# Gram matrices of channel attention by heads on 32 output columns each, keys squared on ScalarE, and a new order of calls

## The chip, the cores and the metric

The kernel runs on the 8 cores of one Trainium2 chip. Each core computes two of the 16 images and exchanges nothing with the others. The time is the device time of the slowest core, in microseconds (us). The engines of a core are TensorE (PE, with its weight loads as PEld), VectorE (DVE), ScalarE (ACT), GpSimd (POOL) and the DMA queues, most of them issued by SyncE (SP).

## The reference

All data are float32. `x` is (16, 96, 64, 64): 96 channels, 4096 tokens for each image.

```python
x = x + channel_attention(_gn(x))      # _gn: group norm, 32 groups of 3 channels
x = x + wkv_mixer(_gn(x))

# channel_attention: 4 heads of hd = 24 channels
qkv = conv1x1(x, w_qkv); qkv = depthwise3x3(qkv, w_dw); q, k, v = split(qkv)
q, k = l2norm over the 4096 tokens of each channel
attn = softmax(einsum('bhcn,bhdn->bhcd', q, k) * temperature)    # 24 x 24 for each head
out = conv1x1(einsum('bhcd,bhdn->bhcn', attn, v), w_proj)

# wkv_mixer: k, v, r = x @ Wk.T, x @ Wv.T, x @ Wr.T; a forward and a backward scan over the tokens
h = sigmoid(r) * 0.5 * (wkv_fwd + wkv_bwd); h = layernorm(h) * g + b; out = h @ Wo.T
```

## The kernel before

Every engine has its own program, a list of calls written out by hand in a fixed order, and semaphores tie the programs together. A call such as `conv(1, 7, 8)` names the image and the pieces. No loop or planner sets the order at run time: what stands first in an engine's list is issued first, and an instruction that waits holds everything behind it on its engine.

**Queries and keys.** `conv(n, i)` computes 1x1 and 3x3 convolution of q and k at once for 128 tokens: seven accumulated matmuls of 128 (or 96) rows by 192 output channels into half of `qk_bank`. Two such blocks are a pair `pr` (16 pairs for an image). For image 0, pairs 8 to 15 are made by DVE instead (`qk_conv`: 1x1 results in padded tiles, nine taps) and put into token rows by PE transposes, `turn`. ACT's `copy_qk` (L1088) copies a pair from PSUM to one of two tiles `qk_sb`, token rows by 2 x 192 channels. `gram(n, pr)` (L598) then multiplies the pair by itself: for each of the two blocks and each of two pairs of heads one matmul with 96 stationary and 96 moving columns. The 96 channels are q and k of two heads, so that the two 96x96 results hold all dot products wanted, and others that are not. `qk_bank`'s two halves alternate, so the conv of pair `pr` needs the copy of pair `pr-2`, and the copy needs the gram of pair `pr-2`.

**Attention.** After the 16th pair, DVE reads the diagonals (`squared_norms`, L1446), ACT inverts the norms (`norms_inverse`), DVE scales the rows (`scale_rows`, L1456), PE transposes them with an identity (`cosines`, L612), DVE applies the other norm and a mask (`logits`, L1464), ACT makes the softmax over 96 columns (`softmax`, L1100), DVE normalises into `attn` (L1481), PE multiplies it with the projection weights (`projection_weights`), and DVE copies the product to `mixT`. `project` applies it to the convolved values, `residual` (L1495) adds to x in `xy`, and `spread_of`, `group_variance2`, `group_norm2` and `weights_kvr` make the second group norm and fold it into the mixer's weights.

**Values.** `value_1x1` on PE and ACT, then nine taps: `value_conv` (L1441) on DVE has seven, each 2.3 us for half an image; ACT has `first_tap` and `side_tap`, the latter added by a DMA that POOL issues (`add_taps`).

**Mixer.** For each image 12 steps of 512 tokens: `keys` and `values` on PE (L679, L696, two or four matmuls at different output rows of one bank), `climb` (running maximum, L1546), `rise_of`, ACT's `weigh` and `invert`, `scan` (L1572), `denominator`, `value_scan` (L1596), `numerator`, `divide`; then `accumulate`, `gated`, `centered`, `variance`, `squares`, `deviations`, `output` and `scale_chunk` for eight chunks.

While DVE works at the mixer of image 0, PE still convolves image 1. At the start, PE runs 24 matmuls on zeros (`warm`, L478) between its first real ones; the first group norm goes `statistics`, `moments_of` (DVE), `group_deviation` (PE, L486), `group_spread` (DVE), `group_variance` (PE, L502), `group_norm` (ACT).

## Time and profile before

| | us |
|---|---|
| median of 3 runs (371.7 to 372.67) | 371.75 |
| profiled execution, its own time | 371.76 |
| its span, slowest core (core 2) | 369.9 |
| spans of the 8 cores | 367.7 to 369.9 |
| PE busy | 346.1 (94%) |
| PE weight loads busy | 212.8 (58%) |
| DVE busy | 328.9 (89%) |
| ACT busy | 237.8 (64%) |
| POOL busy | 35.6 (10%) |

The execution's own time is 1.9 us above the span, which runs from the first to the last instruction. A PE that is shown busy is not necessarily at its peak, since its matmuls are pipelined: how much room a group of matmuls takes is read from when the next group starts, not from the durations. Weight loads overlap matmuls.

### The profile page before, as it was taken

How to read it: one execution, taken by the hardware profiler on the slowest of the kernel's cores; microseconds unless marked ns; L12 is line 12 of the kernel's file. 1: busy time of each engine (PE TensorE's matmuls, PEld its weight loads, DVE VectorE, ACT ScalarE, POOL GpSimd, SP SyncE). 2: the span in 40 equal slices, each digit the busy share in tenths (PEclk: the TensorE clock that was granted, in tenths of full speed). 3: DMA queues.
4: the chain of work that ended last, by engine and by line, in shares of the span. 5: the costliest groups of instructions: out<-in, count | busy, mean ns of one | idle time of the engine just before them, and what ended most of it. 6: DMA issues, size and time to landing. Idle time of an engine off the chain costs nothing. (4 is left out here: it accounts for less than half of the span.)

```text
span 369.9 us, 5159 instructions; the slowest of 8 cores (367.7 to 369.9 us)
## 1 busy us (share of the span) xinstructions
PE 346.1 (94%) x1738; PEld 212.8 (58%) x1738; DVE 328.9 (89%) x458; ACT 237.8 (64%) x396; POOL 35.6 (10%) x81
## 2 busy tenths in 40 slices
PE   7999999999999999999999996999999868869994
PEld 6858989986977676488877871433233221212331
DVE  3649999998998899999999999888899699799983
ACT  1062655525966289697795758476997876755773
POOL 9120100150100001000000000010000000000040
PEclk9999999999999999999999999699999998998999
DMA  7994032065220621429501100036200002312066
GB/s 174 250 242 125 2 93 72 0 127 129 42 46 0 114 57 16 73 62 284 76 0 44 36 23 1 0 42 154 34 6 15 0 4 43 54 38 28 10 69 101
DMA packets 8770, 24.84 MB, mean 67 GB/s; under 512 B 2212, under 2 KB 2436, under 8 KB 8168
## 3 DMA queue, kind: packets, MB, share of 16 engines
q1 hardware_dynamic: 6720, 18.59, 19.9%
q0 software_dynamic: 2016, 5.90, 11.9%
q8 instruction: 14, 0.23, 0.3%
q14 instruction: 12, 0.10, 0.1%
q10 hardware_dynamic: 8, 0.02, 0.0%
HBM read 13.43 MB, written 5.90 MB: 52 GB/s over the span
## 5 line engine op out<-in xcount | busy, mean ns | idle before, releaser
L585 PE MATMUL bank<-w_qk,conv_a 128*128 128x192 f32 x288 | 56.1, 330 | 0.0
L585 PE MATMUL bank<-w_qk,conv_b 128*128 128x192 f32 x288 | 54.6, 326 | 0.0
L585 PEld LDWEIGHTS bank<-w_qk,conv_a 128*128 128x128 f32 x288 | 47.3, 189 | 9.3 <-issue 9.2
L585 PEld LDWEIGHTS bank<-w_qk,conv_b 128*128 128x128 f32 x288 | 48.1, 190 | 0.0
L1088 ACT ACTIVATE qk_sb<-bank 128x384 f32<-128x384 f32 x32 | 15.4, 485 | 34.2 <-PE bank L585 17.5
L1572 DVE TENSOR_TENSOR_SCAN den<-keep_space,den,gain_space 128x512 f32<-128x512 f32 x24 | 30.7, 1280 | 3.6 <-ACT gain_space L1167 2.7
L1546 DVE TENSOR_TENSOR_SCAN top<-derived,top,bank 128x512 f32<-128x512 f32 x24 | 30.7, 1279 | 3.4 <-PE bank L719 1.4
L1441 DVE SCALAR_TENSOR_TENSOR v_conv<-mix_space,vec,v_conv 96x2048 f32<-96x2048 f32 x14 | 32.7, 2339 | 0.1
L1441 DVE SCALAR_TENSOR_TENSOR v_conv<-kv_space,vec,v_conv 96x2048 f32<-96x2048 f32 x14 | 32.7, 2341 | 0.0
L1596 DVE TENSOR_TENSOR_SCAN num<-keep_space,num,gain_space 128x512 f32<-128x512 f32 x24 | 30.8, 1281 | 2.2 <-PE bank L734 1.5
L598 PEld LDWEIGHTS bank<-qk_sb 128*96 128x96 f32 x256 | 24.3, 164 | 6.3 <-ACT qk_sb L1088 3.3
L679 PE MATMUL bank<-xy,w_kvr 96*32 96x512 f32 (+1 forms) x160 | 26.0, 617 | 1.6 <-ACT rise_space L1165 0.9
L696 PE MATMUL bank<-xy,w_kvr 96*32 96x512 f32 (+1 forms) x160 | 25.7, 608 | 1.5 <-ACT kv_space L1133 1.5
L434 POOL DMA_DIRECT2D out_dram<-v_conv x14 | 11.1, 808 | 164.8 <-DVE v_conv L1661 164.8
L598 PE MATMUL bank<-qk_sb 128*96 128x96 f32 x256 | 26.1, 251 | 0.0
L1133 ACT ACTIVATE kv_space<-bank 128x512 f32<-128x512 f32 x24 | 14.1, 588 | 18.4 <-PE bank L696 18.4
L1173 ACT ACTIVATE rise_space<-rise_space 128x512 f32<-128x512 f32 x24 | 14.9, 622 | 14.2 <-DVE rise_space L1582 14.2
L585 PE MATMUL bank<-w_qk,conv_c 96*128 96x192 f32 x96 | 23.5, 325 | 0.0
L1430 DVE SCALAR_TENSOR_TENSOR ring_space<-kv_space,taps_ident,ring_space 128x1024 f32<-128x1024 f32 x16 | 20.3, 1276 | 0.1
L754 PE MATMUL bank<-ring_space,w_all 96*96 96x512 f32 x32 | 17.0, 628 | 3.0 <-ACT ring_space L1186 2.9
L719 PE MATMUL bank<-top,taps_ident 128*128 128x512 f32 x24 | 14.0, 668 | 4.3 <-DVE top L1546 4.3
L748 PE MATMUL bank<-v_conv,w_all 96*96 96x512 f32 x32 | 17.5, 635 | 0.1
(201 smaller groups left out, 650.5 us busy)
## 6 DMA issues: line engine op xcount, KB each, us to landing
xy<-x_dram SPq DMA_DIRECT2D x8, 384.0 KB, 9.4
out_dram<-v_conv POOLq DMA_DIRECT2D x14, 192.0 KB, 3.8
conv_c<-x_dram SPq DMA_DIRECT2D x12, 128.0 KB, 4.7
v_conv<-ring_space POOLq DMA_DIRECT2D x2, 768.0 KB, 9.0
out_dram<-xy SPq DMA_DIRECT2D x1, 1536.0 KB, 8.3
conv_a<-x_dram SPq DMA_DIRECT2D x8, 144.0 KB, 3.1
conv_b<-x_dram SPq DMA_DIRECT2D x8, 144.0 KB, 4.9
out_dram<-xy SPq DMA_DIRECT2D x1, 1152.0 KB, 6.7
```

Of the source, the lines that this page charges most:

```text
L585: ins = mm(acc, rows, weight, start=(b == 0), stop=(b == 6))
L598: ins = mm(gram_bank[0:C, (2 * n + p) * C:(2 * n + p + 1) * C], part, part, start=(pr == 0 and h == 0 and p == 0), stop=(pr == PAIRS - 1 a ...
L679: ins = mm(acc[row:row + size, :], w_kvr[n][:, 0, channel:channel + size], lane_tokens(n, s, reverse), start=True, stop=True)
L696: ins = mm(acc[row:row + size, :], w_kvr[n][:, 1, channel:channel + size], lane_tokens(n, s, reverse), start=True, stop=True)
L748: mm(norm_bank[n][c][0:C, :], center, v_conv[n][:, chunk(n, c)], start=True, stop=True).then_inc(S["centered"], 1)
L754: mm(norm_bank[n][c][0:C, :], average, ring[c % RING], start=True, stop=True).then_inc(S["var"], 1)
L1088: run(qk_sb[pr % 2][:, :, :], qk_bank[pr % 2][:, 0:4 * C].rearrange("p (h o) -> p h o", h=2), ACT.Copy).then_inc(S["qk_sb"], 1)
L1430: STT(acc, src, dw_qk[:, column:column + 1], acc, ALU.mult, ALU.add).then_inc(S["qk_taps"], 1)
L1441: STT(acc, src, dw_v[:, tap:tap + 1], acc, ALU.mult, ALU.add, accum_out=total).then_inc(S["v_conv"], 1)
L1546: SCAN(now, neg_decay[:, p:p + 1].broadcast_to([LANES, L]), k[:, :], edge, ALU.add, ALU.max).then_inc(S["top"], 1)
L1572: SCAN(now, a, b, edge, ALU.mult, ALU.add).then_inc(S["den"], 1)
L1596: SCAN(now, a, b, edge, ALU.mult, ALU.add).then_inc(S["num"], 1)
```

## The change

A pair's gram becomes eight matmuls, four heads for each of the two blocks of 128 tokens. `qk_sb` gets for each head 73 columns: 24 squares of k, 24 k, 24 q and a column of ones that POOL sets once. The stationary side is q and the one (25 columns), the moving side squares, k and q (72 columns), and head h writes to rows 32h to 32h+24 of the gram bank. Row 24 of a head so holds the sums of the squared keys. ACT makes the squares in a second instruction for each pair. The attention works on tiles of 128 rows and 24 columns: `key_norms` copies the sums of squares to the head's 32 rows with four small matmuls by a one-hot, `scale_rows`, `cosines` and the mask go, the softmax is one instruction, and `attn` is written by four instructions of 24x24. `projection_weights` is one matmul. `own_columns` on DVE makes once the tile that picks the diagonal.

```diff
-        qk_sb = [sb(f"qk_sb{s}", [128, 2, 2 * C]) for s in range(2)]
+        qk_sb = [sb(f"qk_sb{s}", [128, 2, HEADS, GRAM + 1]) for s in range(2)]
...
+                pe.wait_ge(S["ones"], 2)
                 for pr in pairs:
-                    pe.wait_ge(S["qk_sb"], count(n, "qk_sb", pr + 1))
+                    pe.wait_ge(S["qk_sb"], count(n, "qk_sb", 2 * (pr + 1)))
...
-                    for h in range(2):
-                        for p in range(2):
-                            part = qk_sb[pr % 2][:, h, p * C:(p + 1) * C]
-                            ins = mm(gram_bank[0:C, (2 * n + p) * C:(2 * n + p + 1) * C], part, part,
+                    for t in range(2):
+                        for h in range(HEADS):
+                            part = qk_sb[pr % 2][:, t, h, :]
+                            ins = mm(gram_bank[32 * h:32 * h + HD + 1, n * GRAM:(n + 1) * GRAM], part[:, 2 * HD:], part[:, 0:GRAM],
...
-            def cosines(n):
+            def key_norms(n):
+                pe.wait_ge(S["key_sum"], count(n, "key_sum", 1))
...
+                for h in range(HEADS):
+                    ins = mm(small[32 * h:32 * h + 32, C:C + HD], ones_rows[h], key_sums[n][:, :], start=True, stop=True)
...
-                    run(qk_sb[pr % 2][:, :, :], qk_bank[pr % 2][:, 0:4 * C].rearrange("p (h o) -> p h o", h=2),
-                        ACT.Copy).then_inc(S["qk_sb"], 1)
+                    both = qk_bank[pr % 2][:, 0:4 * C].rearrange("p (t h o) -> p t h o", t=2, h=HEADS)
+                    run(qk_sb[pr % 2][:, :, :, HD:GRAM], both, ACT.Copy).then_inc(S["qk_sb"], 1)
+                    run(qk_sb[pr % 2][:, :, :, 0:HD], both[:, :, :, 0:HD], ACT.Square).then_inc(S["qk_sb"], 1)
...
+                TS(key_sums[n][:, :], gram_part(n, 0), -WIDEST, WIDEST, ALU.max, ALU.min).then_inc(S["key_sum"], 1)
+                STT(probs[n][:, :], gram_part(n, 2), 1.0, own[:, :], ALU.mult, ALU.mult,
+                    accum_out=norms[n][:, HD + 1:HD + 2]).then_inc(S["sumsq"], 1)
...
+                STT(probs[n][:, :], gram_part(n, 1), norms[n][:, HD + 2:HD + 3], norms[n][:, 0:HD], ALU.mult, ALU.mult).then_inc(S["logit"], 1)
...
+                for h in range(HEADS):
+                    rows = slice(32 * h, 32 * h + HD)
+                    TS(attn[rows, h * HD:(h + 1) * HD], probs[n][rows, :], norms[n][rows, HD + 6:HD + 7], None, ALU.mult).then_inc(S["attn"], 1)
...
-            warm(*range(12))
-            tap_weights(*range(4))
+            warm(*range(7))
+            tap_weights(0, 1)
```

With the packing go the loads: `w_all` is 7 blocks of 36 KB instead of 10, and `taps_ident`, loaded after it, carries the projection weights and the temperature (97 more columns of 128 rows).

The lists of calls of all engines but SP are written anew. Three places follow, word for word; `bank2` is the gram bank, `bank7` the bank of small results.

On PE at the start, `bank0<-bonus_v` are the warming matmuls, L462 (after: L467) the tap weights, L486 (L491) `group_deviation`, L502 (L507) `group_variance`. Before:

```order
L478 MATMUL bank0<-bonus_v1,bonus_v0 128x256 x12
L462 MATMUL bank2<-kv_space 128x384
L462 MATMUL bank3<-kv_space 128x192
L462 MATMUL bank4<-kv_space 128x384
L462 MATMUL bank5<-kv_space 128x192
L478 MATMUL bank0<-bonus_v1,bonus_v0 128x256 x6
L486 MATMUL bank7<-moments_t0,w_kvr1 96x1
L495 MATMUL bank1<-moments_t0,select 128x1 x4
L502 MATMUL bank7<-moments_t0,select 128x1 x4
```

And after:

```order
L483 MATMUL bank0<-bonus_v1,bonus_v0 128x256 x7
L467 MATMUL bank2<-kv_space 128x384
L467 MATMUL bank3<-kv_space 128x192
L483 MATMUL bank0<-bonus_v1,bonus_v0 128x256 x6
L467 MATMUL bank4<-kv_space 128x384
L483 MATMUL bank0<-bonus_v1,bonus_v0 128x256 x3
L491 MATMUL bank7<-moments_t0,w_kvr1 96x1
L483 MATMUL bank0<-bonus_v1,bonus_v0 128x256
L507 MATMUL bank7<-moments_t0,select 128x1 x4
```

Two warming matmuls and one tap product less stand ahead of `group_deviation`, and `group_mean` (L495) no longer stands between it and `group_variance`.

On PE in the mixer of image 0, with `qk_sb` the gram, `bank3<-xy0` the keys and `bank4<-xy0` the values. Before, two pairs of gram stand between a conv and the keys and values of step 2:

```order
L585 MATMUL bank0<-w_qk,conv_c1 128x192
L598 MATMUL bank2<-qk_sb0 96x96 x4
L598 MATMUL bank2<-qk_sb1 96x96 x4
L679 MATMUL bank3<-xy0,w_kvr0 32x512 x4
L696 MATMUL bank4<-xy0,w_kvr0 32x512 x4
```

And after, at the first keys of image 0:

```order
L657 MATMUL bank7<-spreads0,select 96x1 x2
L604 MATMUL bank2<-qk_sb1 25x72 x8
L604 MATMUL bank2<-qk_sb0 25x72 x8
L681 MATMUL bank3<-xy0,w_kvr0 32x512 x4
L698 MATMUL bank4<-xy0,w_kvr0 32x512 x4
L590 MATMUL bank1<-w_qk,conv_a0 128x192 x3
```

The gram now has the keys' kind of output, 32 rows for each matmul. Up to the last gram PE's list goes 59 times, instead of 30, from calls of that kind to the others or back; it has 23 runs of gram instead of 21.

On DVE at the attention of image 1, `probs1` and `norms1` are the attention's tiles, `num` and `den` the scans, `mix_space` and `v_conv0` `accumulate` and `gated` of image 0. Before:

```order
L1631 TENSOR_TENSOR kv_space<-keep_space,rise_space 128x512
L1546 SCALAR_TENSOR_TENSOR top<-derived,top,bank3 128x512
L1647 SCALAR_TENSOR_TENSOR mix_space<-mix_space,bias_kvr0,kv_space 96x512
L1446 SCALAR_TENSOR_TENSOR probs1,norms1<-bank2,taps_ident 96x96 x2
L1449 TENSOR_SCALAR norms1<-norms1 96x2
L1654 SCALAR_TENSOR_TENSOR v_conv0<-v_conv0,mix_space 96x512
L1453 TENSOR_SCALAR norms1<-norms1 96x2
L1456 TENSOR_SCALAR probs1<-bank2,norms1 96x96 x2
L1458 TENSOR_TENSOR norms1<-norms1,vec 96x2
L1554 TENSOR_TENSOR rise_space<-bank3,top 128x512
```

And after:

```order
L1586 TENSOR_TENSOR rise_space<-bank3,top 128x512
L1485 TENSOR_SCALAR key_sums1<-bank2 128x24
L1486 SCALAR_TENSOR_TENSOR probs1,norms1<-bank2,own 128x24
L1679 SCALAR_TENSOR_TENSOR mix_space<-mix_space,bias_kvr0,kv_space 96x512
L1628 SCALAR_TENSOR_TENSOR num<-keep_space,num,gain_space 128x512
L1686 SCALAR_TENSOR_TENSOR v_conv0<-v_conv0,mix_space 96x512
L1491 TENSOR_SCALAR norms1<-norms1 128x1
L1493 TENSOR_SCALAR norms1<-bank7 128x24
L1679 SCALAR_TENSOR_TENSOR mix_space<-mix_space,bias_kvr0,kv_space 96x512
L1637 TENSOR_TENSOR keep_space<-bonus_v1,num 128x512
L1578 SCALAR_TENSOR_TENSOR top<-derived,top,bank3 128x512
```

The read of the gram bank now stands ahead of two scans, both first `accumulate` and the first `gated`, which stood before it.

On POOL the clearing of image 1's value tile and two of the DMAs that add side taps stand at other places among the border clears.

## Rows read from the trace of the kernel before

**Rows 1.** The page: busy time, share of the span, instructions.
```profile
PE 346.1 (94%) x1738; PEld 212.8 (58%) x1738; DVE 328.9 (89%) x458; ACT 237.8 (64%) x396; POOL 35.6 (10%) x81
```
**Rows 2.** Stretches: us, busy us (instructions) of PE, PEld, DVE, ACT, POOL; PEclk, DMA, GB/s.
```profile
40.00:50.00 10.00, 10.00 (x64) 9.50 (x63) 9.82 (x11) 9.23 (x10) 1.20 (x9) 1.00 0.01 2
...
210.00:220.00 10.00, 10.00 (x65) 7.87 (x64) 9.98 (x14) 4.70 (x10) 0.00 (x0) 1.00 0.15 34
...
230.00:240.00 10.00, 8.81 (x23) 3.74 (x22) 8.35 (x17) 4.63 (x10) 0.00 (x0) 0.66 0.00 1
```
**Rows 3.** Waits of DVE: who waited <- for whom: us in total, times, longest.
```profile
DVE xy L1495 <- PE bank L633: 3.1, 5, 1.0
DVE den L1572 <- ACT gain_space L1167: 2.7, 2, 1.6
...
DVE moments_t L1392 <- PE bank L486: 2.3, 1, 2.3
...
DVE probs L1446 <- PE bank L598: 1.4, 1, 1.4
...
DVE top L1546 <- PE bank L679: 1.4, 1, 1.4
...
DVE gain_space L1430 <- ACT gain_space L1034: 1.0, 1, 1.0
...
DVE gn L1506 <- PE bank L648: 0.7, 1, 0.7
```
**Rows 4.** PE in order of time: start us, us, line, out<-in, shape xrecords (two per matmul).
```profile
26.40 4.46 PE L557 MATMUL bank<-xy,w_v 96*96 96x512 f32 x10
30.69 1.14 PE L585 MATMUL bank<-w_qk,conv_a 128*128 128x192 f32 x6
...
40.66 0.84 PE L598 MATMUL bank<-qk_sb 128*96 128x96 f32 x8
41.34 1.17 PE L585 MATMUL bank<-w_qk,conv_a 128*128 128x192 f32 x6
...
124.61 1.07 PE L679 MATMUL bank<-xy,w_kvr 96*32 96x512 f32 x8
125.49 1.04 PE L696 MATMUL bank<-xy,w_kvr 96*32 96x512 f32 x8
126.46 0.92 PE L598 MATMUL bank<-qk_sb 128*96 128x96 f32 x8
127.34 1.06 PE L696 MATMUL bank<-xy,w_kvr 96*32 96x512 f32 x8
128.19 1.07 PE L679 MATMUL bank<-xy,w_kvr 96*32 96x512 f32 x8
129.19 1.24 PE L585 MATMUL bank<-w_qk,conv_a 128*128 128x192 f32 x6
```
**Rows 5.** Groups of one shape on DVE and ACT: xcount | busy us, mean ns.
```profile
L1446 DVE SCALAR_TENSOR_TENSOR probs<-bank,taps_ident 96x96 f32<-96x96 f32 x4 | 0.9, 250 | 1.4 <-PE bank L598 1.4
...
L1464 DVE SCALAR_TENSOR_TENSOR probs<-bank,norms,w_all 96x96 f32<-96x96 f32 x4 | 1.1, 302 | 0.1
...
L1088 ACT ACTIVATE qk_sb<-bank 128x384 f32<-128x384 f32 x32 | 15.4, 485 | 34.2 <-PE bank L585 17.5 <-PE bank L598 10.6 <-PE bank L549 6.2
...
L1186 ACT ACTIVATE ring_space<-bank 96x512 f32<-96x512 f32 x16 | 9.3, 583 | 6.1 <-PE bank L748 6.1
```
**Rows 6.** The start in order of time, on PE and on DVE.
```profile
11.70 2.86 PE L478 MATMUL bank<-bonus_v 128*128 128x256 f32 x12
14.39 0.25 PE L486 MATMUL bank<-moments_t,w_kvr 96*96 96x1 f32 x2
...
22.65 0.88 DVE L1408 TENSOR_SCALAR conv_a<-conv_a,gscale,gshift 128x1152 f32<-128x1152 f32 x1 [2.60 <-DMA conv_c<-x_dram]
```
**Rows 7.** Projection and residual of image 1 in order of time, on PE and on DVE.
```profile
234.30 3.62 PE L633 MATMUL bank<-v_conv,mixT 96*96 96x512 f32 x4
...
236.33 0.75 DVE L1495 SCALAR_TENSOR_TENSOR xy<-bank,derived,xy 96x512 f32<-96x512 f32 x1 [0.74 <-PE bank L633]
```

More of the change, by code:

```diff
@@ L802, in _ @@
-            gram(0, 4, 5)
-            conv(0, 13, 14, 15)
-            turn(0, 16)
-            gram(0, 6)
-            turn(0, 17, 18)
+            conv(0, 8)
+            value_1x1(0, 5, 6)
+            conv(0, 9)
+            value_1x1(0, 7)
+            conv(0, 10)
+            group_mean(1)
+            gram(0, 3, 4)
+            conv(0, *range(11, 15))
+            gram(0, 5)
+            conv(0, 15)
+            turn(0, 16, 17)
+            gram(0, 6, 7)
+            turn(0, 18, 19)
+            gram(0, 8)
@@ L821, in _ @@
-            turn(0, 29, 30, 31)
-            gram(0, 13, 14, 15)
-            value_1x1(1, *range(4, 8))
-            conv(1, 0, 1)
-            cosines(0)
-            conv(1, 2, 3)
+            turn(0, 23, 24, 25)
+            value_1x1(1, 4)
+            turn(0, 26)
+            gram(0, 11)
+            turn(0, 27, 28, 29)
+            gram(0, 12, 13)
+            turn(0, 30, 31)
+            gram(0, 14, 15)
+            conv(1, 0)
+            key_norms(0)
+            conv(1, 1, 2)
+            value_1x1(1, 5)
@@ L827, in _ @@
+            conv(1, 3)
+            gram(1, 0)
+            value_1x1(1, 6)
             projection_weights(0)
+            value_1x1(1, 7)
+            project(0, 0)
+            value_mean(0)
             conv(1, 4)
[L829 to L830 removed]
+            project(0, 1, 2)
+            group_mean2(0)
+            project(0, *range(3, 8))
             conv(1, 5)
[L832 to L834 removed]
+            group_variance2(0, 0, 1, 2)
@@ L934, in _ @@
             keys(1, 4)
+            values(1, 4)
+            numerator(1, 0)
+            centered(0, 7)
+            values(1, 5)
             output(0, 4)
+            keys(1, 5)
             variance(0, 7)
-            numerator(1, 0)
             rise_of(1, 4)
@@ L1769, in _ @@
-            value_conv(1, 1, 5)
+            rise_of(0, 4)
+            divide(0, 1)
+            value_conv(1, 1, 5)
+            scan(0, 3)
+            denominator(0, 3)
+            climb(0, 5)
+            numerator(0, 2)
+            rise_of(0, 5)
+            scan(0, 4)
             value_scan(0, 3)
-            divide(0, 2)
-            climb(0, 5)
+            denominator(0, 4)
+            climb(0, 6)
             numerator(0, 3)
-            rise_of(0, 5)
-            value_conv(1, 1, 6)
@@ L1955 @@
     head = np.arange(HD)
-    order = np.concatenate([[h * HD + head, C + h * HD + head] for h in range(HEADS)]).ravel()
+    order = np.concatenate([[C + h * HD + head, h * HD + head] for h in range(HEADS)]).ravel()
     chan = np.zeros((128, 7), int)
```

828 lines of the change are left out of this document (406 added, 422 removed).

## The prediction, made before the changed kernel had run

> **What bounds the kernel now.** The busy shares first: PE is busy for 94% of the span, DVE for 89%, ACT for 64% [rows 1]. Two engines share the bound, so the stretches come next: from 30 to 220 us PE is busy without a gap and DVE nearly so (9.8 of 10 us at 40, 9.98 at 210) [rows 2]. From there on PE has no more convolutions and DVE alone is near full, with holes where image 1 passes its attention and second group norm (8.35 of 10 us at 230) [rows 2]. DVE does 328.9 us of work in 369.9 us, so 41.0 us of idle time is all that any relief of PE can turn into time, and much of that is start and end. The third view is therefore DVE's waits [rows 3]: whatever the change takes from PE, it pays only where DVE stood waiting. The fourth is PE in order of time, for the room that a gram takes and what it costs to change from one kind of matmul to another [rows 4].
>
> **PE: the gram.** Room is read from start to start. A pair of gram takes 41.34 - 40.66 = 0.68 us for 8 records between two other calls [rows 4]; 32 pairs make 21.8 us. The new pair is 16 records with 72 moving columns. Does it run four heads at once? The trace has that form with wide operands: the keys, 8 records to four groups of 32 output rows, take 125.49 - 124.61 = 0.88 us, while one 512-column matmul on 96 rows takes (30.69 - 26.40)/5 = 0.86 us [rows 4]. So four groups run in the time of one. By columns, one of the new pair's eight matmuls would take 0.86 x 72/512 = 0.12 us; two rounds of four make 0.24 us, and that is the lower bound. The upper bound is that the heads do not overlap: eight times 0.12 plus the start of each is 1.0 us. I take 0.35, near the lower end, since the keys are the nearest row in kind; the 0.11 above it is for 16 short loads of weights. 32 pairs then make 11.2 us, which saves 10.6 us.
>
> The switch is not free. Values after keys start 0.88 us later, but the gram after those values 0.97 us later, and convolution after keys 129.19 - 128.19 = 1.00 us later [rows 4]: 0.09 to 0.12 us for each change of kind. PE's order has 29 more such changes up to the last gram, 29 x 0.11 = 3.2 us. The Trainium skill (TensorEngine Tiling (Array Packing), Key Properties) says that tiles work independently and that a change of the tiling mode drains TensorE; this is the rule that speaks against the change. By its first half alone PE would save 21.8 - 7.7 us, by the second it gives some back; both agree with the two readings above, and no figure for the drain is taken from it. PE is left with 10.6 - 3.2 = 7.4 us less work before the last gram, between 21.8 - 7.7 - 3.2 = 10.9 us less and 32.0 + 3.2 - 21.8 = 13.4 us more.
>
> **ACT.** A copy of 384 columns takes 0.485 us, and a Square of 512 columns out of PSUM 0.583 us [rows 5]: 0.77 ns for a column, so a Square of 192 takes 0.34 us and, overlapped with its neighbour, some 0.23. 32 of them add 7 to 11 us to 237.8 us [rows 1]. They stand ahead of the mixer's exponentials of image 0, for which `scan` on DVE waits; DVE waits 2.7 us in two places for these now [rows 3]. The cover is ACT's idle third. I charge 0.7 us, with 0 and 3 as ends.
>
> **DVE's own work.** Of the 96x96 operations, two at 0.250 and two at 0.302 us for an image [rows 5], and of the scaling and the maximum of that size, one of 24 columns each remains. These have fixed costs, so less than half goes. I count 0.8 us less for each image, since `attn` now takes four instructions instead of two, and 0.4 us more for `own_columns`: -1.2 us in all, with 0 and -2.5 as ends.
>
> **The start.** DVE waits 2.3 us for `group_deviation` over both images, nearly all for image 0 [rows 3]: its matmul starts at 14.39 us, behind six warming matmuls that take 14.39 - 11.70 = 2.69 us, 0.45 each [rows 6]. The new order has two of those and one tap product less ahead of it, and the variance no longer stands behind `group_mean`. That gives 1.3 us at the deviation and a little more at the scale. It does not all arrive: DVE then waits until 22.65 us for the input block of its first `normalize` [rows 6], which comes by DMA, and the fewer bytes of `w_all` ahead of it bring that forward by only about 0.4 us. After it DVE waits 1.0 us for ACT's first tap [rows 3], which the new order issues one 1x1 result earlier. I take -1.0 us: 0.4 from the DMA and 0.6 of the 1.0. From there DVE is full, so a head start is kept.
>
> **The middle.** DVE's 1.4 us wait for the last gram of image 0 [rows 3] stays: PE has more `value_1x1` ahead and less gram, and the Square of the last pair now comes between the last transpose and the last gram. The wait of 1.4 us for keys of step 1 [rows 3] goes, because a `value_conv` of 2.3 us now lies between the first two `climb`s: -1.4. Against this, the attention of image 0 on DVE now follows its logits with nothing between, so DVE sits through ACT's softmax: +0.7 us, one short activation, a read of its sum and the way there and back. And the first `climb` is placed earlier in DVE's list, two `value_conv`s sooner, so it waits for the first keys: +0.9. Of the 3.1 us that the residuals wait for PE [rows 3], 1.0 belongs to image 0 and goes as the projections start earlier: -1.0.
>
> **Image 1's attention.** Before, DVE reads the gram of image 1 as PE completes it, and the chain gram, attention, projection, residual then runs against a PE whose clock has fallen: the granted clock is 0.66 from 230 to 240 us [rows 2], after PE idled between small calls, and four records of the projection take 3.62 us [rows 7]. DVE waits 0.74 us there for the first residual, and 0.7 us for the group mean [rows 3, 7]. The new order reads the gram ahead of two scans and puts a whole `scan` between the attention and the first residual; PE, 7.4 us lighter, can deliver by then. I take -1.6 for the residuals and the mean, and -0.6 for the first scan of image 1, which has one more `gated` ahead of it.
>
> **The sum.** -1.2 (own work) - 1.0 (start) - 1.4 (keys) - 1.0 (residuals of image 0) - 1.6 (image 1) - 0.6 (its first scan) + 0.7 (softmax) + 0.9 (first climb) + 0.7 (ACT) = -4.5 us. From the profiled execution's 371.76 us this is 367.3 us; that execution lies on the median of 371.75, so nothing has to be converted. Most of PE's 7.4 us does not show in it: it lands in the shade of a full DVE.
>
> **The rivals.**
> - *The relief reaches further.* If a pair costs 0.24 us, PE is never behind, the first climb finds its keys (0.9 back), the last gram of image 0 no longer holds DVE (1.4), and the second half closes another 2 to 3 us of holes, as the image 1 chain starts sooner. For it: DVE's hole of 1.65 us from 230 to 240 us [rows 2], which is not the last one. Against it: waits such as those for the scans' exponentials have other causes. 371.8 - 4.5 - 5.0 = 362.3 us.
> - *Nothing comes through.* DVE is full and its work shrinks by only 1.2 us; new waits from the two orders and the Squares eat the start's gain and the closed holes. 371.3 us. Against it: the start's gain and the keys' wait are visible in order and trace.
> - *Slower: the heads do not overlap.* Place: `gram`, from the second pair on. The keys hold an output group for 512 columns, the new matmuls for 72; if loading the weights of one head cannot run under the short matmul of another, the pair costs up to 1.0 us. Point of decision: above 0.68 - 3.2/32 = 0.58 us for a pair, PE has more work than before, and every microsecond of it up to the last gram delays DVE at the first keys and at image 1. At 1.0 us PE has 13.4 us more; the order's earlier reads can't be met, DVE's list covers some 4 of it, and the end moves by about +9: 381 us. The gram's starts would be 1 us apart.
> - *Slower: the clock.* The holes that PE now gets before 220 us let the granted clock fall to its lower level (1.2 instead of 2.4 GHz) earlier, as at 230 us now [rows 2], where a call takes twice its room. Twice 10 us at that level, met by a DVE that waits, gives back the 4.5 and adds 2: 373.8 us. The skill's page TensorE: Matmul & The Clock Gate (HAM oscillation) has idle PE fall back to the low clock; the row at 230 us agrees with it.
>
> **How the numbers follow.** The forecast, 367.3 us, has a chance of 0.54, with a range of its own from 364 to 370 (the ends of ACT, own work and waits). The further relief has 0.17, nothing 0.11, the heads one after another 0.10, the clock 0.08. Faster by over 0.3% (below 370.6; 0.3% is about what a measurement of this kernel can tell from no change) is 0.71, slower by over 0.3% 0.18, between 0.11. The range takes in the further relief, nothing and most of the clock's case, and leaves out the case of heads in a row: 361 to 374 us.
>
> **What would show it.** Right: starts of 16 gram records within 0.3 to 0.5 us, keys of image 0 some 5 us earlier than 124.6 us, the last gram some 5 us or more before 221 us, DVE's waits for PE at L1495's and the second climb's successors gone, ACT up by 7 to 11 us. The start is shown by the deviation's matmul near 13 us and the first normalize near 22.2 us. Wrong: a pair above 0.58 us; DVE waits for ACT's exponentials in image 0 above 3 us; a granted clock below 1 between 90 and 220 us; or DVE's idle time unchanged near 41 us.

## The result, and the profile after

The changed kernel takes **370.99 us** (median of 20 runs), the kernel before on the same chip 372.27 us (20 runs); the ratio is 0.9947, 95% interval 0.9926 to 0.9969. That is about 2 us less. (The ratio is that of the means of the fast runs, and four of the kernel before's lie near 376 us, so the means differ by 2.0 us and the medians by 1.3.) The forecast was 4.5 us less, 367.3 us: the sign was right, but more than half of the gain is missing. That the time lies in the range says little, since 361 to 374 us takes in no change as well. The profiled execution took 371.31 us with a span of 369.4 us on its slowest core, core 7; the eight cores lie between 366.9 and 369.4 us.

The page's busy line, as [rows 1]:

```profile
PE 340.3 (92%) x1998; PEld 198.0 (54%) x1998; DVE 327.6 (89%) x455; ACT 244.0 (66%) x424; POOL 35.6 (10%) x83
```

PE has 5.8 us less work, ACT 6.2 us more, DVE 1.3 us less. DVE's idle time, 369.4 - 327.6 = 41.8 us, is no smaller than before (369.9 - 328.9 = 41.0). This is one of the signs that the prediction named as speaking against it. The same kind of stretches as [rows 2], core 7:

```profile
210.00:220.00 10.00, 7.74 (x79) 3.29 (x78) 10.00 (x19) 6.96 (x15) 0.00 (x0) 1.00 0.06 15
230.00:240.00 10.00, 8.34 (x14) 2.85 (x13) 8.64 (x14) 6.04 (x10) 0.00 (x0) 0.67 0.02 6
...
290.00:300.00 10.00, 8.91 (x17) 3.07 (x16) 7.58 (x13) 6.39 (x12) 0.00 (x0) 0.72 0.00 0
```

PE, which had no gap from 210 to 220 us before, is now idle for 2.3 us there. And there is a second stretch with a fallen clock, 0.72 from 290 to 300 us, where the kernel before had 1.00. DVE is idle for 2.4 us of it.

The gram on PE, as [rows 4] (start, us, records):

```profile
45.98 0.71 PE L604 MATMUL bank<-qk_sb 128*25 128x72 f32 x32
46.62 1.24 PE L590 MATMUL bank<-w_qk,conv_a 128*128 128x192 f32 x6
47.70 1.14 PE L590 MATMUL bank<-w_qk,conv_b 128*128 128x192 f32 x6
...
49.00 1.14 PE L590 MATMUL bank<-w_qk,conv_a 128*128 128x192 f32 x6
49.98 1.14 PE L590 MATMUL bank<-w_qk,conv_b 128*128 128x192 f32 x6
...
51.37 0.46 PE L604 MATMUL bank<-qk_sb 128*25 128x72 f32 x16
51.76 1.24 PE L590 MATMUL bank<-w_qk,conv_a 128*128 128x192 f32 x6
...
118.56 1.07 PE L681 MATMUL bank<-xy,w_kvr 96*32 96x512 f32 x8 [0.41 <-DVE w_kvr L1543]
```

Two pairs take 46.62 - 45.98 = 0.64 us and one pair 0.39: 0.32 to 0.39 us a pair, so the four heads do overlap. Six records of the convolution take 47.70 - 46.62 = 1.08 us behind a gram and 49.98 - 49.00 = 0.98 us elsewhere, so the way back from the tiles costs 0.1 us, as forecast. The Trainium skill (TensorEngine Tiling (Array Packing), Key Properties) has tiles that work independently and a drain at each change of tiling mode; both halves agree with these rows. The keys of image 0 start at 118.56 us instead of 124.61.

ACT's two instructions for a pair, and the costliest new group on DVE, as [rows 5]:

```profile
L1110 ACT ACTIVATE qk_sb<-bank 128x384 f32<-128x384 f32 x32 | 15.6, 488 | 31.1 <-PE bank L590 26.0 <-PE bank L604 2.9 <-PE bank L554 1.9
...
L1111 ACT ACTIVATE qk_sb<-bank 128x192 f32<-128x192 f32 x32 | 10.5, 328 | 0.0
...
L1515 DVE TENSOR_SCALAR attn<-probs,norms 24x24 f32<-24x24 f32 x8 | 1.8, 230 | 0.3
```

The start and image 1's projection, as [rows 6] and [rows 7]:

```profile
13.12 0.25 PE L491 MATMUL bank<-moments_t,w_kvr 96*96 96x1 f32 x2
...
237.86 3.45 PE L635 MATMUL bank<-v_conv,mixT 96*96 96x512 f32 x4
```

```profile
20.43 0.88 DVE L1438 TENSOR_SCALAR conv_a<-conv_a,gscale,gshift 128x1152 f32<-128x1152 f32 x1 [1.73 <-DMA conv_c<-x_dram]
...
25.30 1.28 DVE L1460 SCALAR_TENSOR_TENSOR gain_space<-kv_space,taps_ident,gain_space 128x1024 f32<-128x1024 f32 x1 [2.49 <-ACT gain_space L1055]
...
239.88 0.75 DVE L1527 SCALAR_TENSOR_TENSOR xy<-bank,derived,xy 96x512 f32<-96x512 f32 x1 [1.36 <-PE bank L635]
```

The first `normalize` starts 2.2 us sooner, but ACT's first tap is then late by 2.49 us instead of 1.02. Four records of the projection still take 3.45 us, at a fallen clock, and DVE still waits for them. DVE's waits, as [rows 3]:

```profile
DVE top L1578 <- PE bank L721: 3.1, 2, 1.7
...
DVE derived L1552 <- PE bank L736: 2.3, 1, 2.3
...
DVE num L1628 <- PE bank L736: 2.0, 1, 2.0
...
DVE xy L1527 <- PE bank L635: 1.7, 2, 1.4
DVE den L1604 <- ACT gain_space L1189: 1.6, 1, 1.6
DVE moments_t L1422 <- PE bank L491: 1.6, 1, 1.6
DVE top L1577 <- PE bank L681: 1.3, 1, 1.3
DVE mix_space L1663 <- ACT rise_space L1197: 1.2, 1, 1.2
...
DVE gn L1542 <- ACT gn L1138: 0.9, 1, 0.9
DVE den L1602 <- ACT kv_space L1155: 0.8, 1, 0.8
...
DVE norms L1511 <- ACT probs L1122: 0.5, 1, 0.5
```

Put in order of time and set against the waits of before (core 7 against core 2), they give a ledger for the terms of the sum. It compares the slowest core of each kernel, and two of its rows come out otherwise over all eight cores, as is shown further down. The first row is not the difference of the busy times but that of the room, from start to start, of the instructions that the change touches:

| term | forecast | traces |
|---|---|---|
| DVE's own work | -1.2 | -0.5 |
| start, up to the first tap on DVE | -1.0 | -0.8 |
| last gram of image 0 | 0 | -1.4 |
| softmax of image 0 | +0.7 | +0.5 |
| residuals of image 0 | -1.0 | -1.0 |
| first climb | +0.9 | +1.3 |
| keys of step 1 | -1.4 | -1.4 |
| exponentials of image 0's steps | +0.7 | +0.5 |
| residuals and mean of image 1 | -1.6 | -0.1 |
| first scans of image 1 | -0.6 | +1.3 |
| later steps of image 1 | 0 | +0.7 |
| last chunks | 0 | -0.1 |

The sum of the last column is -1.0 us, where the two spans differ by 0.5; the rest is in gaps between short instructions that have no releaser. Up to 220 us DVE had gained nearly 3 us. Behind image 1's gram it gave 1.8 us back, where 2.2 more were to be gained. The experiments ask why.

### The profile page after: what moved, and what is told of

Read it like the earlier page. It is cut to its first block, busy times and chain, and to the rows that moved or that the text cites. A ratio compares the mean times of both kernels' runs of the same rounds, so it can differ in the third digit from the quotient of the medians.

```text
span 369.4 us, 5739 instructions; the slowest of 8 cores (366.9 to 369.4 us)
## 1 busy us (share of the span) xinstructions
PE 340.3 (92%) x1998; PEld 198.0 (54%) x1998; DVE 327.6 (89%) x455; ACT 244.0 (66%) x424; POOL 35.6 (10%) x83
## 4 chain that ended last, share of the span: by engine, by line
PE 45%; DVE 38%; issue 11%; ACT 4%; DVEq 1%; ACTq 0%
DVE v_conv L1471 13%; PE bank L590 9%; DVE den L1604 4%; DVE ring_space L1460 4%; PE bank L681 4%; PE bank L714 4%; PE bank L483 4%; PE bank L698 3%; PE bank L756 3%; PE bank L750 3%; PE bank L635 3%; PE bank L775 2%; PE bank L721 2%; DVE num L1628 2%; DVE xy L1527 2%
## 5 line engine op out<-in xcount | busy, mean ns | idle before, releaser
L590 PE MATMUL bank<-w_qk,conv_a 128*128 128x192 f32 x288 | 56.9, 333 | 0.0
L635 PE MATMUL bank<-v_conv,mixT 96*96 96x512 f32 x32 | 19.0, 711 | 1.7 <-DVE xy L1527 1.7
L735 PE MATMUL bank<-bonus_v,taps_ident 128*128 128x512 f32 x24 | 14.6, 694 | 5.1 <-DVE num L1628 4.0
L750 PE MATMUL bank<-v_conv,w_all 96*96 96x512 f32 x32 | 18.5, 667 | 0.2 <-DVE v_conv L1686 0.2
L1208 ACT ACTIVATE ring_space<-bank 96x512 f32<-96x512 f32 x16 | 9.4, 589 | 12.2 <-PE bank L750 11.2
```

The costliest lines, as they stand in the source:

```text
L590: ins = mm(acc, rows, weight, start=(b == 0), stop=(b == 6))
L635: mm(project_bank[n][c % depth][0:C, :], mixT[n][:, :], v_conv[n][:, c * TC:(c + 1) * TC], start=True, stop=True).then_inc(S["proj"], 1)
L750: mm(norm_bank[n][c][0:C, :], center, v_conv[n][:, chunk(n, c)], start=True, stop=True).then_inc(S["centered"], 1)
```

## Experiments

Four questions: what PE's room is worth, what the squares cost, what the new sequence does without the new gram and the gram without the sequence, and what happens behind image 1's gram.

### What PE's room is worth

```diff
-                    for t in range(2):
+                    for i, t in enumerate((0, 0, 1, 1)):
                         for h in range(HEADS):
```

> The changed kernel, with every matmul of gram issued twice (both sums double, which the cosines divide out), so that a pair takes 0.65 to 0.7 us instead of 0.32 to 0.39 and PE is as busy up to 220 us as before, or 3 us more. Theory A (relief lies mostly in the shade of a full DVE, but the new sequence spends some of it): 372 to 374 us. Rival B (PE's room is the gain, 7 us of it): 376 us or more. Rival D (DVE alone sets the pace): 370.5 to 371.5 us, no change.

Measured: 376.34 us, ratio to before 1.0067 (1.0027 to 1.0107). That is above theory A's range and just in rival B's. A pair took 0.64 us (52.46 to 53.10). DVE's largest new wait, on core 3, is for the last gram of image 0:

```profile
DVE key_sums L1485 <- PE bank L604: 2.4, 1, 2.4
```

That wait did not exist in the changed kernel, and 0.6 us more stand at 77 us and 0.4 at 162 us. 32 pairs of 0.3 us more make some 10 us of PE work, and 4 to 5 us of time (375.17 against 371.31 us in the profiled executions, 376.34 against 370.99 in the medians): PE's room is worth about half of itself in this direction, and not the whole, as rival B had it.

In the other direction, a kernel that leaves 7 of 8 matmuls of gram out:

```diff
                         for h in range(HEADS):
+                            if 0 < pr < PAIRS - 1 and (t or h):
+                                continue
```

> The changed kernel, leaving out 7 of the 8 matmuls of gram in all pairs but the first and the last of each image, so that the attention's sums are wrong; PE has some 7 us less work in 28 pairs (0.35 to about 0.1 us each). With gram issued twice it had 10 us more and the time was 5.4 us longer. Theory P (PE's room is worth about half of itself on both sides): 367 to 368 us. Rival D (at the changed kernel's gram PE is no longer behind, and DVE alone sets the pace to 220 us): 370 to 371.5 us. Rival K (the further holes of PE let its clock fall before 220 us): above 372 us, with a granted clock of 0.5 to 0.9 between 90 and 210 us.

Measured: 372.92 us, ratio 1.0001 (0.9973 to 1.0028). Theory P falls: with less work on PE nothing more is won, and against the changed kernel's 0.9947 something is lost. From 90 to 213 us, before any clock falls, DVE has 118.45 us of work done instead of 118.15: all that the missing matmuls win there is 0.3 us. The time is rival K's, and the clock does fall earlier, at 215 us on five of the eight cores, though not between 90 and 210 us, where K had it (core 0: us, busy of PE, PEld, DVE, ACT, POOL, PEclk):

```profile
212.00:220.00 8.00, 6.06 (x50) 1.50 (x50) 7.90 (x17) 5.67 (x11) 0.00 (x0) 0.73 0.06 15
```

But this fall is not all of the loss: cores 0 and 2, which have it, are the shortest (367.8 and 366.5 us), and core 7, which has not, is the longest (370.3 us), with a DVE wait of 2.52 us near 340 us. How the loss is made up stays open. The 0.3 us are enough to say that PE is hardly behind any more in the changed kernel up to 213 us; *the relief reaches further* falls.

### The squares

```diff
-                    run(qk_sb[pr % 2][:, :, :, HD:GRAM], both, ACT.Copy).then_inc(S["qk_sb"], 1)
-                    run(qk_sb[pr % 2][:, :, :, 0:HD], both[:, :, :, 0:HD], ACT.Square).then_inc(S["qk_sb"], 1)
+                    run(qk_sb[pr % 2][:, :, :, HD:GRAM], both, ACT.Copy).then_inc(S["qk_sb"], 2)
```

> The changed kernel, leaving out ACT's squares (the columns of squares hold ones, so the norms of k are wrong); ACT has 7 to 8 us less work, and the copy of a pair is handed to gram 0.25 us sooner. My charge for the squares was 0.7 us: 370.3 us. Rival Q (the squares are hidden entirely): 370.8 to 371.2 us. Rival R (ACT is late for the rises and gains of image 0, 1.18 us of DVE's wait at 158 us among them, through the squares): 368 to 369 us.

Measured: 371.47 us, ratio 0.9945 (0.991 to 0.998), where the changed kernel has 0.9947. The intervals are too wide to tell 0 from the 0.7 us that was charged; the traces decide. DVE's wait at 158 us was 0.96 us without the squares and 1.18 with them, and no other wait of DVE between 30 and 210 us changes with them. So they cost 0.2 us, and the half microsecond that the ledger has there comes mostly from the order of calls.

### The gram without the sequence, the sequence without the gram

The new gram in the old sequence needed three placings, since the new attention's sums of squares (`key_norms`) and its `floors` on DVE must come ahead of ACT's `norms_inverse`, which the old sequence has early.

> The new gram and attention, with the sequence of calls of before on every engine; only the matmuls that sum the squares of k over channels stand where the attention needs them (behind one value_1x1 after the last gram of image 0, behind the first centered after that of image 1). Theory A (the new sequence earns the gain up to about 235 us and gives most of it back behind it; the gram itself earns little because DVE is full): 371 to 373 us, DVE idle some 33 to 35 us in its large waits as before, of which only the 1.4 us wait for the last gram of image 0 is gone. Rival B (the lighter PE is what earns, whatever the sequence): 368.5 to 370 us. Rival C (the many changes of tile form and ACT's squares cost more than the room saved, only the sequence hides it): above 373.5 us.

Measured: 397.2 us. That is in rival C's range, but by another cause than C's. DVE waited 4.7 us near 100 us for the first tap of image 1 on all eight cores. ACT stood in `norms_inverse(0)`, and behind it in ACT's list the evictions of the 1x1 convolutions, for which PE waited:

```profile
97.07 2.02 PE L562 MATMUL bank<-xy,w_v 96*96 96x512 f32 x2 [3.84 <-ACT kv_space L1060]
```

On six cores a granted clock of 0.81 followed, up to some 240 us (core 0: us, busy of PE, PEld, DVE, ACT, POOL, PEclk):

```profile
140.00:160.00 20.00, 20.00 (x149) 13.96 (x146) 19.24 (x25) 17.99 (x31) 1.53 (x7) 0.81 0.16 27
```

The two others had 1.00 there and took 375.4 and 374.2 us. Against the kernel before, about 5 us go with the chain and 20 with the clock.

> The new gram and attention with the old sequence, again, with the sums of the squares of k placed later on PE (behind conv(1, 0), and behind values(0, 11)) and ACT's inverse norms behind value_1x1(1, 6) and squares(0, 0), so that PE does not stand 4 us before DVE reads the gram. Theory F (the 25 us of the first placing came from that hole of PE, after which the clock stayed at 0.81 of full for 140 us): no such stretch, 371 to 374 us. Rival C (the new gram is slow in the old sequence whatever the holes): above 380 us again.

Measured: 380.8 us, ratio 1.0184 (1.0137 to 1.0231). No 0.81 any more, so that part of the expectation held, but the time is rival C's: `norms_inverse(0)` still stood ahead of the first tap of image 1 (DVE: 2.4 us), and DVE waited 2.1 us for the sums of image 1. This is core 0, with 372.7 us. The slowest cores, 3 and 7 (378.9 and 379.0 us), had a granted clock of 0.50 from 108 to 115 us besides, behind a hole of PE of 2.9 us (which core 0 has too, without a fall), and DVE waited 6.3 us at image 0's projections there, where core 0 waited 0.5. So most of this time, too, goes with the clock.

```diff
+            first_tap(1, 0)
             norms_inverse(0)
-            first_tap(1, 0)
```

> The new gram and attention in the old sequence, a third time, with what the attention's other chain wants moved as little as can be: ACT's inverse norms of image 0 behind the first tap of image 1 (DVE waited 2.4 us for that tap), the sums of squares of k of image 1 behind variance(0, 0), and floors(1) behind rise_of(0, 11) on DVE. Theory B' (the gram earns by itself once its chain does not block the queues): 369 to 371.5 us. Rival A' (without the sequence the gram earns nothing, since DVE does not wait for PE enough): 371.5 to 373.5 us. Rival C (the form costs more than it saves, 380.8 us as before): above 376 us.

Measured: 372.94 us, ratio 1.0011 (0.9979 to 1.0044). The new gram in the old sequence is worth nothing that the runs can tell: rival A'. The traces show that this nothing is a sum. DVE's wait for the last gram of image 0 is gone on four cores and 0.6 us on the others, instead of 1.4, but its waits from 95 to 230 us are 4.3 to 5.3 us instead of 3.0. The new attention's chain does not fit the old sequence without new waits, so the price of the gram alone stays open.

> The gram and attention of before, with the new sequence of calls. One call is placed apart: the transposes of image 1 stand behind the first centered. PE has 10.6 us more gram and 3.2 us less changes of form, so 7 us more by 220 us. Theory A: the first keys and the last gram come later against DVE's list, and the sequence counts on them: 373 to 376 us, with DVE waits above 1 us at the first climb of image 0 and at the gram of image 1. Rival B': the sequence earns by itself, whatever the gram: 370 to 371.5 us. Rival (PE is on the path all along): 378 us, the whole 7 us.

Measured: 407.04 us, again with a clock of 0.81 on some cores; the others took 381.9 to 382.6 us, which is above every case as well.

> The old gram and attention with the new sequence, again, with the transposes of the attention placed later on PE (behind conv(1, 1), and behind variance(0, 0)), so that PE does not stand idle before them. Theory F: clock at 1.00 between 90 and 210 us, 374 to 378 us, since PE has 7 us more work than the sequence was made for, as with gram issued twice (376.3 us). Rival (the sequence earns by itself): 370 to 371.5 us. Rival (the old attention's chain of transposes does not fit the new sequence, wherever they stand): above 380 us.

Measured: 380.95 us, ratio 1.0203 (1.0146 to 1.0261). The clock kept 1.00 from 105 to 200 us, as theory F had it, but the time is that of the last rival, the old attention's chain. DVE's waits on core 0 agree:

```profile
DVE norms L1480 <- ACT norms L1114: 2.9, 1, 2.9
DVE probs L1473 <- PE bank L598: 2.1, 1, 2.1
```

So neither half earned by itself in any placing that was tried. Against the kernel before, the new gram in the old sequence has 1.0011, the old gram in the new sequence 1.0203, both together 0.9947. The 1.0203 holds the misfit of the old attention too; the gram issued twice, 1.0067, is nearer to the new sequence with a PE as busy as before. By either number the new sequence counts on the room that the gram makes.

### The tail

> The changed kernel up to the last gram of image 1 (some 215 us), and behind it the old relative sequence of the calls that are left, on PE, ACT and DVE; start and middle unchanged. Theory A (the tail of the new sequence gives back 1.3 us at the first scan of image 1 and 0.8 us in its later steps, besides 1.5 us never earned at its residuals): 368.5 to 370 us. Rival E (the tail's waits are set by the chain from the gram through the attention to the residuals and by the granted clock, not by the sequence): 370.5 to 372 us, with new waits of the same sum elsewhere.

Measured: 373.21 us, ratio 1.0008 (0.9978 to 1.0039), above the ranges of both; theory A falls as it was put. But two cores of the one profiled execution tell more than the median. Cores 4 and 5 have the same waits within 0.1 us up to 306 us, and spans of 364.9 and 371.4 us. Between 306 and 320 us (core 4 first, then core 5):

```profile
306.00:312.00 6.00, 6.00 (x31) 1.46 (x32) 5.96 (x9) 4.41 (x8) 0.00 (x0) 1.00 0.00 0
312.00:320.00 8.00, 6.87 (x27) 1.79 (x25) 7.31 (x14) 5.04 (x9) 0.79 (x1) 1.00 0.39 74
```

```profile
306.00:312.00 6.00, 5.92 (x19) 1.10 (x20) 4.87 (x7) 2.49 (x6) 0.00 (x0) 0.50 0.00 0
312.00:320.00 8.00, 8.00 (x16) 2.24 (x16) 2.42 (x3) 2.87 (x6) 0.00 (x0) 0.52 0.10 25
```

and on core 5 DVE's longest wait of the whole tail:

```profile
319.45 0.69 DVE L1659 TENSOR_TENSOR kv_space<-bank,rise_space 128x512 f32<-128x512 f32 x1 [5.58 <-PE bank L736]
```

The hole of PE before the fall is there on both cores, and so are those before it (0.30 and 1.25 us). The fall is not (core 4 first, then core 5):

```profile
305.95 1.06 PE L698 MATMUL bank<-xy,w_kvr 96*32 96x512 f32 x8 [1.52 <-ACT kv_space L1156]
```

```profile
306.08 1.94 PE L698 MATMUL bank<-xy,w_kvr 96*32 96x512 f32 x8 [1.53 <-ACT kv_space L1156]
```

One program, one execution, 6.5 us apart, by a clock at 1.2 instead of 2.4 GHz for most of 14 us. What decides between the two cores no run shows. Since the slowest core sets the time, a fall on one core is enough. This made the clock a theory to be tested, by filling PE's holes:

```diff
+            def fill(stage, units):
+                into, ready, at = (...)[stage]
+                pe.wait_ge(S[ready], at)
+                for _ in range(units):
+                    mm(into[:, 0:128], ident_full, ident_full, start=True, stop=True)
...
+            fill(2, 9)
             keys(1, 6)
...
+            fill(2, 7)
             numerator(1, 4)
```

> The changed kernel with 65 added matmuls of 128 columns (0.2 us each at the full clock, results read by nobody) in front of calls of PE behind image 1's gram that wait, so that the holes of 0.7 to 2.5 us at 218 to 237, 287 to 297 and 316 to 341 us are filled and PE's clock need not fall. Theory F (the granted clock of 0.5 after such holes is what gives the gain back): granted clock 1.00 from 224 to 242 and from 288 to 296, DVE's waits at 240 (1.36 us), 263 (1.75) and 294 us (2.26) gone or smaller, 366 to 368 us. Rival G (the waits are the chain of calls itself, the clock only goes with them): 370 to 371.5 us. Rival H (the added work comes on top, since the holes move): 372 us or more.

> The same filling, 59 matmuls of 128 columns, in the kernel with the changed sequence up to the last gram of image 1 and the old relative sequence behind it, at its own holes (217 and 221 us, then 285 to 341 us). There one core with a fallen clock from 306 to 320 us took 371.4 us and one without it 364.9 us, with waits of DVE alike up to 288 us. Theory F: all cores like the second, 368 us or less on the clock of the chip (span 365 to 366). Rival G: 372 to 373.5 us as without the filling. Rival H: 374 us or more.

(The filling is 62 matmuls in fill_new, 21 of them ahead of 240 us, and 54 in fill_old; the counts in the three expectations are a little high.)

Measured: fill_new 369.65 us, ratio 0.9899 (0.9845 to 0.9953); fill_old 369.41 us, ratio 0.9877 (0.9827 to 0.9927), against 373.21 us and 1.0008 without the filling. Both are better than rival G and about 1.5 us above theory F's times. (On the chip of these two, seven of the eleven runs of the kernel before lay near 375.8 us, which makes the ratios smaller than the times do.) In fill_old all cores came to 364.9 to 368.1 us. In fill_new some had a mean clock of 0.57 from 228 to 240 us (core 7, 368.6 us) and some did not (core 0, 364.6 us). Because the changed kernel had been timed on another chip, it and three filled forms ran once more on one:

> The changed kernel itself, unaltered, beside its filled forms on one chip: 370.5 to 371.5 us against 372 for the kernel before, and some cores with a granted clock of 0.5 for 6 to 10 us near 228 and 290 us. Theory F and its rivals differ only in the others' distance from it.

> Only the 41 filling matmuls from 287 us on; nothing ahead of the residuals of image 1. Theory F1 (the fallen clock at 288 to 296 and 326 to 340 us costs DVE the 2.3 us it waits for the numerators there, on every core): 1.5 to 2.5 us below after_again, DVE's wait of 2.26 us near 294 us gone on all cores. Rival G (a wait of the same size comes back a step later): within 0.7 us of after_again.

> fill_new once more, beside after_again: 369.5 to 370 us if the difference of 1.3 us to the changed kernel (370.99 and 369.65 us, on different chips) is real; equal to fill_late if, as its slowest core with a clock of 0.5 from 228 to 240 us shows, the early filling was too short to hold the clock on all cores; within 0.5 us of after_again if it was the chips.

> fill_new with the early filling made longer: 44 instead of 31 matmuls of 128 columns between 213 and 237 us, the new ones ahead of values(0, 11), of value_mean(1) with its 1-column matmuls, of project(1, 0) and of project(1, 2). Theory F2 (the early fall costs 2 to 3 us more on the cores that have it: 364.6 us for a core without, 368.6 us with it in fill_new): all cores near 365 to 366 us, 367 to 368 us in all. Rival G: as fill_new. Rival H (the added work pushes the projections of image 1): above 370.5 us.

| kernel | us | ratio to before | spans of the cores |
|---|---|---|---|
| after_again | 371.21 | 0.9959 (0.9933 to 0.9985) | 367.2 to 369.1 |
| fill_late | 368.98 | 0.9907 (0.9873 to 0.9941) | 365.5 to 367.6 |
| fill_new_again | 369.52 | 0.9915 (0.9880 to 0.9951) | 364.6 to 367.7 |
| fill_more | 368.62 | 0.9890 (0.9843 to 0.9937) | 364.8 to 366.5 |

What the filling does at 288 us, first in the changed kernel (core 7), then in fill_late (core 1):

```profile
285.42 1.02 PE L736 MATMUL bank<-num,taps_ident 128*128 128x512 f32 x2
288.88 1.97 PE L681 MATMUL bank<-xy,w_kvr 96*64 96x512 f32 x4 [2.45 <-ACT rise_space L1187]
290.79 2.08 PE L735 MATMUL bank<-bonus_v,taps_ident 128*128 128x512 f32 x2
292.65 1.91 PE L736 MATMUL bank<-num,taps_ident 128*128 128x512 f32 x2
```

```profile
286.36 1.02 PE L736 MATMUL bank<-num,taps_ident 128*128 128x512 f32 x2
287.22 2.17 PE L783 MATMUL bank<-taps_ident 128*128 128x128 f32 x18
289.83 1.08 PE L681 MATMUL bank<-xy,w_kvr 96*64 96x512 f32 x4 [0.44 <-ACT rise_space L1203]
290.84 1.12 PE L735 MATMUL bank<-bonus_v,taps_ident 128*128 128x512 f32 x2
291.80 1.02 PE L736 MATMUL bank<-num,taps_ident 128*128 128x512 f32 x2
```

The keys and the first of the numerator's two products behind the hole take 1.0 us each from start to start instead of 1.9, and DVE's wait of 2.26 us for L736 is gone, and on all eight cores of fill_late the clock is 1.00 from 285 to 345 us. fill_late alone is 2.2 us below the changed kernel beside it: theory F1. The longer early filling of fill_more adds 0.4 us to that, less than the intervals can tell, and the time is 0.6 us above theory F2's. Its trace does show the mechanism (core 5, 230 to 240 us, clock 1.00 with PE full):

```profile
230.00:240.00 10.00, 10.00 (x54) 6.58 (x53) 9.84 (x16) 5.92 (x10) 0.00 (x0) 1.00 0.01 2
```

DVE waits for no residual of image 1 there, only 0.92 us for the second group norm, which is 1.9 us less than on core 2 of the kernel before. The other waits are untouched by the clock; in fill_more they read

```profile
DVE top L1603 <- PE bank L721: 3.1, 2, 1.8
...
DVE num L1653 <- PE bank L736: 2.0, 1, 2.0
```

to the tenth as in the changed kernel. They are 1.39 us at climb(1, 1), 0.8 at scan(1, 0), 1.75 at climb(1, 3), 1.98 at value_scan(1, 3) and 1.64 at scan(1, 4). Are they open to another order?

```diff
-            climb(1, 0, 1)
-            accumulate(0, 6)
-            gated(0, 6)
+            climb(1, 0)
+            accumulate(0, 6)
+            gated(0, 6)
+            climb(1, 1)
+            accumulate(0, 7)
```

> The changed kernel with the filling matmuls of fill_new, and three swaps at the waits that filling left: accumulate(0, 6) and gated(0, 6) between climb(1, 0) and climb(1, 1), accumulate(0, 7) ahead of scan(1, 0), scale_chunk(0, 3) and gated(0, 7) between climb(1, 2) and climb(1, 3) on DVE; numerator(1, 2) ahead of the last receptance on PE. Theory T (DVE's waits of 1.39, 0.82, 1.75 and 1.98 us between 250 and 285 us are a matter of what stands in DVE's and PE's lists there, so they were open to the new sequence and it missed them): three of the four fall below 1 us, and the end comes 1.5 to 2.5 us sooner than in fill_new, 367 to 368 us. Rival U (the chain of keys, rises and exponentials sets these steps, and what is moved opens the same hole a step later): 369 to 370 us.

Measured: 371.75 us, ratio 0.9972 (0.9946 to 0.9999), worse than fill_new and above the ranges of both cases. The 1.39 and 1.75 us went (0 and 0.57), and came back further on:

```profile
DVE den L1626 <- ACT gain_space L1211: 4.2, 1, 4.2
```

So it is rival U in kind: what was moved opened the hole further on, where DVE waits for ACT. Which of the swaps, the one on PE or those on DVE, made the 4.2 us no run shows.

## Why the prediction missed

**What held.** The heads overlap (0.32 to 0.39 us a pair against 0.35), changes of kind cost 0.1 us, the keys of image 0 start 6 us sooner (5 forecast), and the last gram ends 8.6 us sooner (221.5 to 212.8 us). The terms of the middle came out within 0.4 us, but for one; the start gave 0.8 of 1.0 us. DVE's part in the start was otherwise made up than forecast: the first `normalize` came 2.2 us sooner on the slowest cores and 1.2 us in the mean of eight (0.4 forecast, but the input block arrives at another time on each core), and the wait for ACT's first tap grew where it was to shrink. The 0.8 stands on more than one trace: the first tap on DVE starts at 26.8 us in the mean of 32 cores with the old start and at 25.9 in the mean of 96 with the new start and the new gram.

**Step 1, a gain that was not counted.** "DVE's 1.4 us wait for the last gram of image 0 stays" was wrong to the good: gram(0, 15) was ready and the wait went. Only with the gram issued twice did it come back (2.4 us). PE's 7 us did reach DVE there.

**Step 2, image 1's attention (-1.6, measured -0.1).** The mechanism, a lighter PE that delivers the residuals in time, works for a PE at its full clock: in fill_more the term is -1.9 us. But the step took PE's state from the order of the calls alone. A PE with less work waited more here (0.95, 0.85, 0.68 and 2.12 us between 213 and 226 us), and a fallen clock followed (core 7; two records of the projection took 1.1 us at the full clock):

```profile
225.59 0.41 PE L621 MATMUL bank<-taps_ident,attn 128*96 128x96 f32 x2 [2.12 <-DVE attn L1515]
...
227.18 1.85 PE L635 MATMUL bank<-v_conv,mixT 96*96 96x512 f32 x2
```

The size was wrong for another reason as well. [rows 3] are the waits of one core, and the 2.8 us that the residuals and the mean cost there were the exception. DVE's waits (us) in the two stretches that matter, on cores 0 to 7 of the profiled executions:

| | cores 0 to 7 | mean |
|---|---|---|
| 230 to 250 us, before | 1.3, 1.1, 2.8, 1.8, 1.5, 1.2, 1.7, 1.2 | 1.6 |
| 230 to 250 us, after | 0.8, 2.7, 0.8, 0.8, 0.8, 0.8, 2.7, 2.7 | 1.5 |
| 230 to 250 us, fill_more | 0.9 on all | 0.9 |
| 268 to 345 us, before | 5.1, 3.7, 5.1, 3.6, 3.7, 3.7, 3.6, 3.7 | 4.0 |
| 268 to 345 us, after | 6.4, 5.9, 4.8, 5.9, 6.3, 5.9, 5.9, 5.9 | 5.9 |
| 268 to 345 us, fill_more | 3.6 on all | 3.6 |

Five cores of the changed kernel did get the residuals in time. On the three others the clock was at 0.50 to 0.67 from 230 to 240 us, and they paid 2.7 us; the slowest is one of them. Even on all cores at the full clock the stretch gives 0.6 us in the mean, less than half of the 1.6 us forecast. The clock was among the rivals, with 0.08; its place was put before 220 us, where it stayed at 1.00 in the changed kernel's profiles. The forecast itself should have carried it behind 220 us, where [rows 2] already had it.

**Step 3, the steps of image 1 (0, measured +0.7).** Taken as unchanged. The new order has a hole of 2.45 us on PE at 286 us, where the keys of step 6 wait for ACT's exponentials. The clock falls behind it or in a later hole on every core: DVE waits 2.26 us at 294 us on five cores, 2.6 us at 339 us on two and 1.2 us on one. The kernel before had a comparable wait (2.0 us at 318 us) on two cores, one of them its slowest, and 0.5 us on the others. So the ledger's +0.7 is that of the two slowest cores; over all cores it is +1.9 (the table). With that hole and the later ones filled, 2.2 us come back. This is the largest single part of the missing time.

**Step 4, the first scans of image 1 (-0.6, measured +1.3).** One more `gated` ahead of the first scan was said to help. Two climbs stand back to back twice, and each second one waits for PE's rise of the first: 1.39 us, which the kernel before had too, and 1.75 us, which it had not. The scan's wait for ACT went from 1.08 to 0.81 us only. These are the same at either clock.

**Step 5, sizes.** The squares cost 0.2 us, not 0.7. DVE's own work fell by 1.3 us as a sum of busy times, about as forecast, but the room of the changed instructions by 0.5 us only, which is what time is made of. The attention of one image went from 3.0 to 2.6 us of DVE time, because the four `attn` instructions of 24x24 take 1.05 us from start to start where the two of before (96x48 each) took 0.31.

Of the rivals, *nothing comes through* (371.3 us) is nearest in time, though not in its reasons: much came through and part was given back. What remains open: the spans' difference is half a microsecond from the ledger's sum; what decides on which cores, and where, the clock falls; and the effect of the early holes alone is below what the runs can separate.

## What to carry to other kernels

Where one engine is relieved, ask what it does in the time won: here PE had more short holes, its clock fell behind some of them, and the calls behind cost twice as much, just where DVE waited for them. Read a wait on all cores before counting it as a gain: the 2.8 us on the slowest core were 1.1 to 1.8 us on the seven others. Compare the cores of one execution with each other, since the same program with and without the fall is a free experiment. A new form of a computation and the order of calls around it are one change: taken apart, here, neither gave a gain, since each needed the other's places.

## What was not expected of the hardware

Useless matmuls made the kernel faster. Fill_more issues 85 matmuls of 128 columns that nobody reads, PE is busy for 350.8 instead of 340.4 us, and the time is 2.6 us shorter than after_again's.

The clock fell behind very short waits too: in fill_new, core 7, at 228 us, behind waits of only 0.34 and 0.48 us, with two records of 96 columns between them and eight of one column behind them. On core 0 of the same execution the same waits were followed by no fall.

The clock of 0.81 of full, on six cores of old_order up to 240 us and on two of old_gram, followed a hole of PE of about 4 us near 95 us. In the profiles of the kernels without that hole no core had it. But two cores of old_order and six of old_gram had the hole and no 0.81, and in two executions of gram_twice, which has no such hole, two cores had a mean clock of 0.80. So that the hole is its cause is argued, not shown. The Trainium skill (TensorE: Matmul & The Clock Gate, Seeing it yourself) tells of a peak-current limit that takes a die to 13/16 of the clock, 0.81, when three cores or more run dense matmuls. The number agrees; that all eight cores here keep 1.00 for some 190 us at a busy share above 90% does not, and no run shows what sets it off.
